# Gram products of the layer norms as two 64-token halves on two column tiles

**Profiler page.** One profiled execution on the slowest core, in us unless ns is written; L12 is line 12 of the kernel. 1 busy time (PEld: TensorE's weight loads), 2 busy tenths in 40 slices (PEclk: granted clock), 3 DMA queues, 4 the chain that ended last, 5 costly groups with the idle time before them and its releaser, 6 DMA issues. The chain is left out here.

```text
span 6950.0 us, 103430 instructions
## 1 busy us (share of the span) xinstructions
PE 6400.7 (92%) x35308; PEld 3758.2 (54%) x35308; DVE 4515.5 (65%) x7765; ACT 4483.7 (65%) x10040; POOL 74.0 (1%) x146
## 2 busy tenths in 40 slices
PE   8999999999899999999999999999999999989998
PEld 5555544556455555445565556455565455555555
DVE  3666666666666676666637676666666666766666
ACT  2666666676667666667627666666666666666676
POOL 0000000000000000000000000000000000000000
PEclk9999999999999999999999999999999999999999
DMA  3211122211222211222222211222112222112221
GB/s 126 73 55 47 58 68 67 73 49 49 62 63 71 67 44 55 61 67 73 80 84 73 61 49 55 62 67 73 55 48 57 67 67 73 49 50 61 65 70 37
DMA packets 306886, 440.59 MB, mean 63 GB/s; under 512 B 8353, under 2 KB 271009, under 8 KB 271265
## 3 DMA queue, kind: packets, MB, share of 16 engines
q1 hardware_dynamic: 306336, 433.62, 21.4%
HBM read 299.38 MB, written 134.22 MB: 62 GB/s over the span
## 5 line engine op out<-in xcount | busy, mean ns | idle before, releaser
L347 ACT ACTIVATE mid<-pf,cols 128x1024 f32<-128x1024 f32 x1024 | 1131.9, 1109 | 460.9 <-PE pf L788 459.4
L293 ACT ACTIVATE to<-z,vec 128x128 f32<-128x128 f32 x2048 | 816.2, 482 | 873.4 <-DVE z L532 873.4
L293 ACT ACTIVATE to<-z,tap 128x128 f32<-128x128 f32 x2048 | 986.1, 482 | 343.4 <-DVE z L532 343.4
L788 PE MATMUL pf<-xt,w_up 64*128 64x512 f32 x4096 | 1167.6, 638 | 0.0
L804 PE MATMUL py<-mid,w_down 128*64 128x512 f32 x4096 | 1104.6, 618 | 24.2 <-ACT mid L347 24.2
L293 ACT ACTIVATE z<-z,vec 128x128 f32<-128x128 f32 x2048 | 836.2, 482 | 388.3 <-DVE z L532 383.8
L654 PE MATMUL pg<-to 128*128 128x129 f32 x4096 | 606.6, 308 | 382.5 <-DVE to L590 382.3
L664 PE MATMUL pa<-xa,w_proj 128*128 128x128 f32 x4352 | 856.8, 278 | 14.2 <-issue 8.4
L665 PE MATMUL pa<-xa,w_proj 128*128 128x128 f32 x4352 | 851.6, 278 | 0.0
L654 PE MATMUL pa<-xa 128*128 128x129 f32 x4352 | 850.4, 277 | 0.0
L654 PEld LDWEIGHTS pg<-to 128*128 128x128 f32 x4096 | 554.4, 217 | 429.9 <-DVE to L590 295.1
(11 more groups left out here) (109 smaller groups left out, 7064.9 us busy)
## 6 DMA issues: line engine op xcount, KB each, us to landing
xa<-x_dram SPq DMA_DIRECT2D x68, 1024.0 KB, 6.1
xa<-x_mid_dram SPq DMA_DIRECT2D x68, 1024.0 KB, 6.2
xt<-x_dram SPq DMA_DIRECT2D x64, 1024.0 KB, 6.1
x_mid_dram<-xt SPq DMA_DIRECT2D x64, 1024.0 KB, 5.1
xt<-x_mid_dram SPq DMA_DIRECT2D x64, 1024.0 KB, 6.2
out_dram<-xt SPq DMA_DIRECT2D x64, 1024.0 KB, 5.1
w_proj<-w_proj_dram SPq DMA_DIRECT2D x8, 2072.0 KB, 14.3
w_out<-w_out_dram SPq DMA_DIRECT2D x2, 2048.0 KB, 11.9
```

Source lines behind the costliest of these rows:

```text
L293: last = nc.scalar.activation(dst(i), z[:, s % 2, i, :], ACT.Identity, bias=bias[:, c:c + 1], scale=scale[:, c:c + 1])
L347: nc.scalar.activation(mid[:, u % 2], pf[:, u % 2], ACT.Gelu_apprx_tanh, bias=cols[:, 1 + u % 2:2 + u % 2]).then_inc(mid_done, 1)
L788: last = mm(pf[:, u % 2, par, :], w_up[own, k * P:(k + 1) * P], xt[own, HC * j:HC * (j + 1), 0:T], start=True, stop=True)
```

**Timings so far.**

- time, median of 3 runs: 6951.11 us (6950.53 to 6952.24)
- profiled execution: 6951.79 us, span 6950.0 us
- TensorE matmul busy: 6400.7 us (92%), 35308 instructions
- VectorE, ScalarE busy: 4515.5 us, 4483.7 us (65% each)
- instructions of the three Grams: 4352 (`pa<-xa`), 4096 (`pg<-xt`), 4096 (`pg<-to`)
- idle before the Gram of `to`, for VectorE: 382.3 us
- idle before the up projection: 0.0 us
- idle before the rows broadcast, for VectorE: 15.3 us
- mean load of 128 columns; of 64 columns (`w_down`): 191 to 217 ns; 134 ns

**Task.**

```python
xn = layernorm(x.reshape(b, t, d), ln_attn_g, ln_attn_b)
k, v, r = xn @ Wk, xn @ Wv, sigmoid(xn @ Wr)
states = scan(lambda s, kv_t: decay * s + kv_t, k * v)       # over time
x = x + (r * states @ Wo).reshape(b, t, f, h)
xn = layernorm(x, ln_freq_g, ln_freq_b)
x = x + gelu(conv_over_f(xn, freq_W) + freq_b)               # 3 taps, 64 to 64 channels
xn = layernorm(x, ln_time_g, ln_time_b)
to = depthwise_conv_over_t(xn, time_W) + time_b              # 3 taps, causal
x = x + layernorm(to, time_ln_g, time_ln_b)
x = x + gelu(x @ ffn_W1 + ffn_b1) @ ffn_W2 + ffn_b2          # 64 to 256 to 64
```

**Change tried.** Each Gram of a chunk becomes two products of 64 stationary columns and 65 moving ones, one for the first 64 tokens and one for the last 64, written to the lower and the upper 64 PSUM partitions, that is, on two column tiles of 128x64. The cross block of the Gram, which nothing reads, is no longer computed. The column of ones is kept on both sides of the 128 tokens, so every buffer of x has 130 columns and its data begin at column 1. The next tile's projections are issued chunk by chunk no more: all projection products of a group first, then its Grams. VectorE reads the squares from 64 columns and the sums in two operations of 64 partitions instead of one of 128.

```diff
-        xt = sb("xt", [P, CH, T + 1])
-        xa = [sb(f"xa{i}", [P, QC, T + 1]) for i in range(2)]
-        to = sb("to", [P, CH + 2, T + 1])
+        xt = sb("xt", [P, CH, T + 2])
+        xa = [sb(f"xa{i}", [P, QC, T + 2]) for i in range(2)]
+        to = sb("to", [P, CH + 2, T + 2])
...
+            nc.gpsimd.tensor_tensor(ident_half[:, :], ident[:, 0:H], ident[:, H:T], ALU.add).then_inc(consts_set, 1)
...
-                    link(v.scalar_tensor_tensor(out=bank[:, at:at + T], in0=bank[:, at:at + T], scalar=1.0 / D,
-                                                in1=ident[:, :], op0=ALU.mult, op1=ALU.mult,
+                    squares = bank[:, at + 1:at + H + 1]
+                    link(v.scalar_tensor_tensor(out=squares, in0=squares, scalar=1.0 / D,
+                                                in1=ident_half[:, :], op0=ALU.mult, op1=ALU.mult,
                                                 accum_out=stat[:, SQ:SQ + 1]))
-                    link(v.tensor_scalar(stat[:, MEAN:MEAN + 1], bank[:, at + T:at + T + 1], 1.0 / D, None, ALU.mult))
+                    link(v.tensor_scalar(stat[0:H, MEAN:MEAN + 1], bank[0:H, at:at + 1], 1.0 / D, None,
+                                         ALU.mult), wait=False)
+                    link(v.tensor_scalar(stat[H:T, MEAN:MEAN + 1], bank[H:T, at + H + 1:at + H + 2], 1.0 / D, None,
+                                         ALU.mult))
...
             def gram(bank, at, x, c, first, last, **more):
 
-                return mm(bank[:, at:at + T + 1], x[:, c, 0:T], x[:, c, :], start=first, stop=last, **more)
+                mm(bank[0:H, at:at + H + 1], x[:, c, 1:H + 1], x[:, c, 0:H + 1], start=first, stop=last, **more)
+                return mm(bank[H:T, at + 1:at + H + 2], x[:, c, H + 1:T + 1], x[:, c, H + 1:T + 2], start=first,
+                          stop=last, **more)
...
-                for c in chunks:
-                    q, i = c // QC, c % QC
+                while len(chunks):
+                    q, i = chunks[0] // QC, chunks[0] % QC
+                    part = chunks[:QC - i]
+                    chunks = chunks[len(part):]
...
-                    mm(pa[:, 0:T], w_proj[:, c, 0:P], x[:, i, 0:T], start=c == 0, stop=stop, skip_group_check=True)
-                    mm(pa[:, T:2 * T], w_proj[:, c, P:2 * P], x[:, i, 0:T], start=False, stop=stop, skip_group_check=True)
-                    last = gram(pa, 2 * T, x, i, False, stop, skip_group_check=True)
-                    if i == QC - 1:
+                    for c in part:
+                        xc = x[:, c % QC, 1:T + 1]
+                        mm(pa[:, 0:T], w_proj[:, c, 0:P], xc, start=c == 0, stop=c == CH - 1, skip_group_check=True)
+                        mm(pa[:, T:2 * T], w_proj[:, c, P:2 * P], xc, start=False, stop=c == CH - 1,
+                           skip_group_check=True)
+                    for c in part:
+                        last = gram(pa, 2 * T, x, c % QC, False, c == CH - 1, skip_group_check=True)
+                    if part[-1] % QC == QC - 1:
                         last.then_inc(proj_done, 1)
```

More of the change, by code:

```diff
@@ L30 @@
 T = 128
+H = T // 2
 TPB = TIME // T
@@ L44 @@
 PREP = 17 + NQ - 1
-CHAIN_B = 25
-CHAIN_BATCH = 1 + TPB * (51 + CHAIN_B)
+CHAIN_B = 26
+CHAIN_BATCH = 1 + TPB * (53 + CHAIN_B)
 CHAIN_LAYER = CHAIN_B + BATCH * CHAIN_BATCH
@@ L86, in build @@
         ones = sb("ones", [P, P])
+        ident_half = sb("ident_half", [P, H])
         diag = sb("diag", [P, 2 * T])
@@ L155, in build @@
         N_W_LOADS = 13
+        N_CONSTS = 15
         def tile_loop(eng, body):
@@ L176, in load_xa @@
                     sp.wait_ge(proj_done, run * NQ + (q - 1))
-                sp.dma_start(xa[q % 2][:, :, 0:T], piece(source, n, q)).then_inc(xa_loaded[q % 2], 16)
+                sp.dma_start(xa[q % 2][:, :, 1:T + 1], piece(source, n, q)).then_inc(xa_loaded[q % 2], 16)
             def load_xt(source, n, q):
-                sp.dma_start(xt[:, q * QC:(q + 1) * QC, 0:T], piece(source, n, q)).then_inc(xt_loaded[q], 16)
+                sp.dma_start(xt[:, q * QC:(q + 1) * QC, 1:T + 1], piece(source, n, q)).then_inc(xt_loaded[q], 16)
             def load_w_out(layer):
@@ L203, in tile @@
                     sp.wait_ge(x4_done, it * NH + (q + 1) * (QC // HC))
-                    sp.dma_start(piece(target, own, q), xt[:, q * QC:(q + 1) * QC, 0:T]).then_inc(stored[q], 16)
+                    sp.dma_start(piece(target, own, q), xt[:, q * QC:(q + 1) * QC, 1:T + 1]).then_inc(stored[q], 16)
                     if q == NQ - 1 and after2 is None and layer + 1 < LAYERS:
@@ L257, in _ @@
             nc.gpsimd.memset(stat[:, 15:16], -0.5).then_inc(consts_set, 1)
[L258 to L263, removed]
+            nc.gpsimd.memset(to[:, 0, 1:T + 1], 0.0).then_inc(consts_set, 1)
+            nc.gpsimd.memset(to[:, CH + 1, 1:T + 1], 0.0).then_inc(consts_set, 1)
+            for edge in (0, T + 1):
+                nc.gpsimd.memset(to[:, :, edge:edge + 1], 1.0).then_inc(consts_set, 1)
+                nc.gpsimd.memset(xt[:, :, edge:edge + 1], 1.0).then_inc(consts_set, 1)
+                nc.gpsimd.memset(xa[0][:, :, edge:edge + 1], 1.0).then_inc(consts_set, 1)
+                nc.gpsimd.memset(xa[1][:, :, edge:edge + 1], 1.0).then_inc(consts_set, 1)
             pool.wait_ge(consts_set, 1)
@@ L266, in _ @@
                                     base=0, pattern=[[-1, P]], channel_multiplier=1).then_inc(consts_set, 1)
+            pool.wait_ge(consts_set, N_CONSTS - 1)
+            nc.gpsimd.tensor_tensor(ident_half[:, :], ident[:, 0:H], ident[:, H:T], ALU.add).then_inc(consts_set, 1)
             with pool.Fori(0, LAYERS) as layer:
@@ L277, in _ @@
                         rstd(layer * LN_PER_LAYER + n * LN_PER_TILE + (2 + ln + 1))
-        N_CONSTS = 10
         @block.scalar
@@ L318, in tile @@
                         if s < NG:
-                            affine(lambda i: to[:, 1 + GC * s + i, 0:T], it, 0, s, vec[:, G2], vec[:, B2])
+                            affine(lambda i: to[:, 1 + GC * s + i, 1:T + 1], it, 0, s, vec[:, G2], vec[:, B2])
                         for j in (2 * s - 3, 2 * s - 2):
@@ L331, in tile @@
                             act.wait_ge(to_done, it * NG + (s - 1))
-                        affine(lambda i: to[:, 1 + GC * s + i, 0:T], it, 1, s, tap[:, 2], tap[:, 3],
+                        affine(lambda i: to[:, 1 + GC * s + i, 1:T + 1], it, 1, s, tap[:, 2], tap[:, 3],
                                lambda i: nc.scalar.activation(tap_ps[:, s % 2, i, 1:T], z[:, s % 2, i, 0:T - 1],
@@ L524, in centre @@
                         mean = r[:, T:2 * T].unsqueeze(1).to_broadcast([P, i1 - i0, T])
-                        return link(v.tensor_tensor(z[:, s % 2, i0:i1], src[:, c:c + i1 - i0, 0:T], mean,
+                        return link(v.tensor_tensor(z[:, s % 2, i0:i1], src[:, c:c + i1 - i0, 1:T + 1], mean,
                                                     ALU.subtract), wait=False)
@@ L549, in tile @@
                         if s < NG:
-                            xg = x[:, GC * s:GC * (s + 1), 0:T]
+                            xg = x[:, GC * s:GC * (s + 1), 1:T + 1]
                             if GC * s % QC == 0:
@@ L562, in tile @@
                                 dve.wait_ge(fo_done, it * NH + (j + 1))
-                                xh = x[:, HC * j:HC * (j + 1), 0:T]
+                                xh = x[:, HC * j:HC * (j + 1), 1:T + 1]
                                 v.tensor_tensor(xh, xh, fo[:, j % 2].rearrange("p (c t) -> p c t", t=T),
@@ L584, in tile @@
                             cs = slice(GC * g, GC * (g + 1))
-                            tg = to[:, 1 + GC * g:1 + GC * (g + 1), :]
+                            tg = to[:, 1 + GC * g:1 + GC * (g + 1), 1:T + 1]
                             link(v.tensor_tensor(tg[:, :, 1:T], tg[:, :, 1:T], tap_ps[:, g % 2, :, 1:T], ALU.add))
@@ L616, in add_time_conv @@
                         dve.wait_ge(z_used, (it * 3 + 2) * ZS + (half + 1 if s == 0 else s + 2))
-                        xg = x[:, GC * s + i0:GC * s + i1, 0:T]
+                        xg = x[:, GC * s + i0:GC * s + i1, 1:T + 1]
                         v.tensor_tensor(xg, xg, z[:, s % 2, i0:i1], ALU.add).then_inc(x3_done, 1)
@@ L662, in project @@
                         pe.wait_ge(xa_loaded[q % 2], (run * (NQ // 2) + (q // 2 + 1)) * 16)
-                    stop = c == CH - 1
-                    mm(pa[:, 0:T], w_proj[:, c, 0:P], x[:, i, 0:T], start=c == 0, stop=stop, skip_group_check=True)
-                    mm(pa[:, T:2 * T], w_proj[:, c, P:2 * P], x[:, i, 0:T], start=False, stop=stop, skip_group_check=True)
-                    last = gram(pa, 2 * T, x, i, False, stop, skip_group_check=True)
-                    if i == QC - 1:
+                    for c in part:
[6 more added lines that the diff above has]
+                    if part[-1] % QC == QC - 1:
                         last.then_inc(proj_done, 1)
@@ L748, in tile @@
```

(8 more changed lines are left out.)

**Outcome.** Run time went down by 2.6%.

The changed kernel takes 6771.25 us (median of 4 runs, 6769.99 to 6774.97) against 6950.94 us: ratio 0.9742, 95% interval 0.9725 to 0.9759. It is 180 us faster, or 2.6%. The profiled execution has a span of 6768.2 us at a mean granted clock of 0.95 (before: 6950.0 us at 0.98).

What follows compares the result with a forecast made beforehand. TensorE was taken to bound the attention, frequency convolution and Gram of x stage. Net 6.8 us for 32 tiles (218 us) plus 13 us ahead of the loops, less ScalarE waits, was taken as 210 us: 6740 us, range 6610 to 6880.

Steps and rivals of the forecast that it cites:

- A Gram falls to about 0.12 us: Each Gram of one chunk, split on two column tiles: 0.12 us instead of 0.22, a saving of 0.10.
- Grams in the time convolution give nothing: Time convolution, VectorE busy 19.49 of 20.00 us: split Grams that fill VectorE's stage save nothing.
- the last 8 Grams: End of the time convolution: its last 8 Grams lie on the path and save 0.8 us a tile.
- 128 Grams ahead of the tile loops give 13 us: Ahead of the tile loops: 128 split Grams save 13 us in all.
- 73 Grams in the stage with the Gram of x save 7.3 us a tile: Attention and frequency convolution stage: 64 Grams of x and 9 projection Grams on the path save 7.3 us a tile.
- such waits: Across the kernel: some of the saving returns as waits for ScalarE, about 20 us in all.
- A change of mode costs 0.11 us: TensorE, changing between full array and column tiles: about 0.11 us each, read from the first projection product after a down projection.
- Half of the 18 projection Grams after the time convolution give 0.9 us a tile: After the time convolution: half of 18 projection Grams count, since they fill a wait, saving 0.9 us a tile.
- VectorE's reading of the sums in two operations instead of one: VectorE's reading of the Gram sums: the prediction gave this extra operation no cost.
- the 2.2 us a tile for changes of mode: On the path of each tile: about 20 more changes between full array and column tiles cost 2.2 us.

**Why the prediction was right, and where its terms were off.**

Main cause: the two halves of a Gram work at the same time on two column tiles of TensorE, which takes a Gram from about 0.22 to 0.117 us, and the 64 Grams of x of each tile lie in a stage that TensorE bounds. With only the Gram of x split the kernel took 6816.1 us, 135 of the 180 us; with both halves put on one column tile, TensorE's instructions otherwise the same and one more operation on VectorE, a Gram took 0.235 us and the kernel 7050.2 us, slower than before by 99.

- *A Gram falls to about 0.12 us, worked out from the down projection, which already ran on two column tiles.* Right: 0.117. Its rows gave 0.13, and why it took 0.12 it doesn't say. What carried it was that the four loads of 64 columns there end within 0.20 us. That loads overlap is not enough for this: with both halves on one column tile they overlap too, and two of them end within 0.19 to 0.20 us. Four in that time are two on each tile, and in the changed kernel the two halves' loads do start within 0.01 us of each other. The Trainium skill (TensorE: Matmul & The Clock Gate, section "Part 3: Packing small matmuls — row/col tiling") says in its list of what overlaps that a load overlaps with products in flight only where their row groups differ. In the changed kernel's trace both halves use all 128 rows, and the load of the lower half that starts at 3008.53 us runs beside the upper half's product from 3008.53 to 3008.75 us, so here the measurement decides. The same section also names a load into the background weight buffer as one that is pulled ahead, and with that the trace agrees.
- *Grams in the time convolution give nothing, since VectorE sets the pace there.* Right: that stage kept 52.1 us a tile in every version. With only its Gram split the kernel gained 25 us, through the last 8 Grams (0.89 us a tile; 0.8 forecast), while the idle before these Grams grew by 96 us.
- *128 Grams ahead of the tile loops give 13 us.* Right: the starts show 11.7 us.
- *73 Grams in the stage with the Gram of x save 7.3 us a tile, less the changes of mode.* Here lies the shortfall: that stage became only 4.3 us shorter. The saving of a Gram itself was as forecast. Of the missing 3 us, waits before the frequency convolution take 1.5 (idle 67.9 to 115.8 us over 32 tiles); once TensorE is quicker, ScalarE's gelu ends last there more often. The prediction allowed about 20 us for such waits in all; this one alone took 48. Another 0.9 us are the nine projection Grams: with the projection Grams alone split, this stage took 68.89 us instead of 68.84, so three round trips between the tile modes eat all that they save. And 0.4 us are the attention products, whose first pass after a group of Grams lasts 0.10 us longer, four times a tile.
- *A change of mode costs 0.11 us.* Too low. With the projections put back chunk by chunk, a chunk took 0.91 us where its products add up to 0.56. That is 0.35 us for a round trip, or 0.17 to 0.18 for each change on average. The trace of the kernel before had shown only the first product's delay, not the gap before it nor the slower first pass. The Trainium skill (TensorEngine Tiling (Array Packing), section "Key Properties") says that changing the tiling mode drains the engine. With that the gap of 0.15 instead of 0.06 us ahead of the whole-array product agrees.
- *Half of the 18 projection Grams after the time convolution give 0.9 us a tile.* With the projection Grams alone split, the stages after the time convolution shortened by 0.43 us, after all changes of mode: a gain of 0.59 behind the centring less 0.16 before it, where five chunks in two groups pay two round trips.
- VectorE's reading of the sums in two operations instead of one was put at nothing. With only the Gram of x split, the way from the statistics of x to the centring grew from 2.99 to 3.11 us a tile, 4 us in all.

So the mechanism and the place of the gain were right. A tile gained 5.3 us where 6.8 were forecast, and the 1.5 us between them are as much as the waits before the frequency convolution took: 180 us instead of 210. That the 2.2 us a tile for changes of mode seem to fit is a balance and no confirmation. Each change cost more than was taken, while a Gram saved 0.107 us (0.224 to 0.117) and not 0.10, and of the 18 later projection Grams only half had been counted.

**What to carry to other kernels.**

Two products of 64 stationary columns and the same 128 rows ran side by side on two column tiles, loads included, when they wrote different PSUM halves: 0.117 us a Gram against 0.235 us when both wrote the same half. A pair that the kernel already runs in this way tells the rate beforehand. Group them: a round trip of 0.35 us between whole array and column tiles eats the saving of three such pairs of 65 columns. And count only the instructions in stages that the engine bounds: here a third of the split products gave three quarters of the gain. In such a stage ask which engine comes next: here ScalarE took back 1.5 us a tile.

**What the runs showed of the hardware that was not expected.**

With the projections chunk by chunk, TensorE's clock stood at its lower level (0.50 granted, 1.2 GHz) through the projections ahead of the tiles, 70 to 90 us, although its records fill 20.00 of 20.00 us. In the kernel before, the same stretch, without changes of mode, ran at 1.00:

```profile
70.00:90.00 20.00, 20.00 (x181) 20.00 (x180) 0.00 (x0) 0.00 (x0) 0.00 (x0) 1.00 0.77 217
```

Both kernels' clocks had fallen at about 50 us, after a wait of TensorE. Before, it was back at its upper level soon after the projections went on (mean 0.91 from 50 to 70 us); chunk by chunk it rose only at 167 us, when they had ended. A chunk took 1.57 us there, against 0.91 for the same instructions after the time convolution, at 1.00. Why the second stretch kept its clock is not shown. It began at the upper level and the first at the lower one, and it lasted only from 1985 to 2002 us. A full row of busy time is thus no sign that the engine runs at its upper clock; the granted clock has to be read beside it.

In the time convolutions of the changed kernel, where TensorE waits for VectorE, the clock fell to a mean of 0.81, from 0.93 before (0.59 from 3060 to 3080 us). The stage stayed at 52.1 us, so the lower clock only filled what had been idle.
